# A fused decoder layer on one core: the first batch's start taken apart by groups, and tables of places of its own for the first and the last batch

## The chip, the cores and the metric

One core of one Trainium2 chip. The metric is the time of the whole program in device microseconds, the median of several runs. Every time below is in microseconds (us) unless it says ns.

## What is computed

```python
x = x + attention(layernorm(x), Wv, bv, Wo, bo)        # q = k = v = layernorm(x) @ Wv.T + bv, 16 heads of 32
x = x + cross_attention(ctx, layernorm(x), b, seq_len) # keys, values: halves of ctx; key bias b, mask by seq_len
x = x + ffn(layernorm(x), w_gate, w_up, w_down)        # silu(gate) * up, int32 weights / 127, hidden 1536
```

x is 8 batches of 512 tokens by 512 numbers, float32, and so is the output. Softmax takes the maximum of each row of scores first.

## The kernel before

The 16 heads form four groups `g` of four heads. Everything is written as one list of steps, made by `layout` (L161 to L296), that all five engines walk in the same order; each engine takes from it the instructions that are its own. A step has a slot: a batch has 64 slots of self-attention (SA), 40 of the stretch between (MID) and 64 of cross-attention (CA), together 168 (`sa_slot`, `ca_slot`), and a slot holds one unit, that is one head's 128 by 512 block of scores. Tables of numbers at L50 to L90 say at which slot, from the start of its group, each step stands. All batches use the same tables.

- `maxima`: TensorE (PE) computes a block of scores into `score_a` (L742), VectorE (DVE) takes its row maxima (L1089). After the 16 blocks of a group, `shift` transposes the maxima on PE (L748), `shift_row` has ScalarE (ACT) round them and send them by DMA into a row of `q_stack` (L915, L919). `probs`: PE computes the block again, transposed, with that row taken off (`score_b`, L758), ACT takes the exponential (L942). The maxima run ahead of the exponentials (`LEAD`, and `LATE` for the first CA blocks).
- `values` multiplies by the values (L776, L770). GpSimd (POOL) adds up the exponentials of a group: `sum_first` (L1201), `sum_third` (L1225), `sum_last` (L1218). In a group marked `"n"` in `SUMS` there is no third addition, the last one (L1215) adds in place, and `denom` on PE (L790) multiplies two tiles by ones instead of one. Then come `divide` (L1104, L1108) and `fold` (ACT L971, DVE L1113), `out_proj` (L818) and `out_add`, the second layernorm (`stats`, `rstd`, `scale`, `norm` L701, `norm_lo` L1065), and `queries`, whose DMAs on SyncE's queue (SP) place the normalized tile in `q_stack` for the CA maxima. In CA, `back_d` and `back_o` take the place of the projection.
- `q_stack` and `k_stack` hold the operands of the scores in two float16 parts. `stack_proj` fills them for SA: for each group three DMAs for `k_stack` and three for `q_stack` (`fill_stack`, L576), 128 KB each. `keys` and `stack_keys` do it for CA. `PE work` in three banks is shared by all other matmuls.
- The FFN of a batch is put into the slots of the next one, from slot 27 on (`FIRST_FFN`), as far as a budget by `LEVELS` allows; the last 19 pieces of the last batch but one are held back to the very end of CA (`HOLD`). The last batch's FFN follows when all else is done. The integer weights of the FFN come in twelve loads: `weights` has SP issue one (L674, L677), `to_half` has ACT turn it into float16 (L994), in the slots 3 + 7c and 9 + 7c of the first batch.

The first batch begins with a list of its own (`first`, L283 to L295). SP issues the loads (L590 to L611). ACT and DVE split the weights `wv` in two parts (L863, L1001), the four tiles are normalized and transposed, and each tile is projected over all 512 columns by 12 matmuls (`proj`, L713), gets its bias (L1072), is transposed (`proj_t`, L723) and split in two parts (ACT L906, DVE L1078). Only when this is done for all tiles does `stack_proj` of the four groups go out: 12 DMAs on SP's queue, 12 on ACT's. Then `tables` builds the mask rows on DVE (nine small operations, L1008 to L1022), and the maxima begin.

## Time and profile before

| | us |
|---|---|
| median of 3 runs (lowest, highest) | 1746.39 (1745.24, 1749.97) |
| the profiled execution, its own time | 1746.59 |
| its span, first to last instruction | 1744.8 |
| PE busy over the span | 1624.6 (93%) |
| POOL, DVE, ACT busy over the span | 1149.6, 1205.2, 989.2 |
| mean granted clock of TensorE | 0.974 |

The profile covers one execution. The time lies 1.79 above the span, for what comes ahead of the first instruction and behind the last one. The engines walk the list in order, so an engine that waits at one step holds back all of its own steps behind it.

### The profile page before, as it was taken

The numbers are of one execution on the slowest core, as the hardware profiler recorded it, in microseconds if no ns is written. First come the engines' busy times: TensorE is split into PE (matmuls) and PEld (weight loads), VectorE is DVE, ScalarE is ACT, GpSimd is POOL, SyncE is SP. The second block draws the span as 40 slices with busy tenths as digits, with TensorE's granted clock in tenths as the row PEclk, the third lists the DMA queues.
The fourth block names the chain that finished last, engine by engine and source line by source line (L and its number), as shares of the span: only waits on it lengthen the run. The fifth ranks groups of instructions, "written<-read, shape, count | busy, mean of one in ns | idle before, by whom it ended". The sixth has DMA issues, their size and how long they took to land.

```text
span 1744.8 us, 34369 instructions
## 1 busy us (share of the span) xinstructions
PE 1624.6 (93%) x13184; PEld 874.8 (50%) x13184; DVE 1205.2 (69%) x2203; ACT 989.2 (57%) x1903; POOL 1149.6 (66%) x810
## 2 busy tenths in 40 slices
PE   4876999999999999999999999999999999999899
PEld 2232435564465545654465644655456544654366
DVE  4766658685777768686687767776686857777142
ACT  2573667546663567636674566735676356745532
POOL 0482589647893598917896478935989278955931
PEclk9786999999999999999999999999999999999899
DMA  6633062103412034111421034120441123210000
GB/s 167 164 125 99 10 119 63 48 22 55 123 36 52 9 73 124 46 31 29 106 78 45 17 55 125 33 59 1 80 117 46 32 37 74 72 45 16 1 13 25
DMA packets 109397, 107.84 MB, mean 62 GB/s; under 512 B 38297, under 2 KB 87833, under 8 KB 108209
## 3 DMA queue, kind: packets, MB, share of 16 engines
q1 hardware_dynamic: 105458, 103.80, 24.1%
q10 hardware_dynamic: 3776, 1.84, 0.8%
q8 instruction: 105, 1.72, 0.4%
q14 instruction: 58, 0.48, 0.1%
HBM read 46.58 MB, written 8.41 MB: 32 GB/s over the span
## 4 chain that ended last, share of the span: by engine, by line
PE 74%; DVE 11%; issue 4%; ACT 4%; POOL 3%; DMA 2%; SPq 1%; ACTq 0%; DVEq 0%; POOLq 0%
PE work L835 17%; PE score_a L742 11%; PE score_b L758 10%; PE work L853 7%; PE attn L770 6%; PE attn L776 6%; DVE negmax L1089 5%; PE work L818 5%; PE work L713 4%; PE work L790 4%; DVE work L1104 2%; ACT probs L942 2%; PE work L701 2%; POOL acc L1218 1%; DVE actT L1065 1%
## 5 line engine op out<-in xcount | busy, mean ns | idle before, releaser
L1089 DVE TENSOR_REDUCE negmax<-score_a 128x1 f32<-128x512 f32 x1024 | 674.6, 683 | 275.4 <-PE score_a L742 271.2
L942 ACT ACTIVATE probs<-score_b 128x512 f32<-128x512 f32 x1024 | 585.2, 597 | 321.7 <-PE score_b L758 299.8
L742 PE MATMUL score_a<-k_stack,q_stack 99*128 99x512 f16 (+1 forms) x1024 | 397.3, 396 | 56.0 <-DVE negmax L1089 37.0
L758 PE MATMUL score_b<-q_stack,k_stack 100*128 100x512 f16 (+1 forms) x1024 | 392.0, 387 | 26.3 <-ACT probs L942 22.7
L1201 POOL TENSOR_TENSOR acc<-probs 128x1024 f32<-128x1024 f32 x128 | 300.0, 2366 | 118.1 <-PE work L790 96.5
L1241 POOL TENSOR_TENSOR hid<-hraw,hid 128x256 f16<-128x256 f32 x192 | 129.1, 673 | 207.0 <-ACT hid L988 207.0
L1225 POOL TENSOR_TENSOR acc<-acc,probs 128x1024 f32<-128x1024 f32 x112 | 263.2, 2363 | 0.0
L1218 POOL TENSOR_TENSOR acc<-acc,probs 128x1024 f32<-128x1024 f32 x112 | 261.8, 2360 | 0.0
L742 PEld LDWEIGHTS score_a<-k_stack,q_stack 99*128 99x128 f16 (+1 forms) x1024 | 100.1, 98 | 261.9 <-DVE negmax L1089 145.6
L835 PE MATMUL work<-x3T,wg 128*128 128x256 f16 x1536 | 200.2, 273 | 4.3 <-DVE actT L1065 4.3
L835 PE MATMUL work<-x3T,wu 128*128 128x256 f16 x1536 | 200.0, 273 | 0.0
L853 PE MATMUL work<-wd,hid 128*128 128x512 f16 x768 | 183.6, 379 | 0.0
L835 PEld LDWEIGHTS work<-x3T,wg 128*128 128x128 f16 x1536 | 148.5, 98 | 55.4 <-DVE actT L1065 10.5
L835 PEld LDWEIGHTS work<-x3T,wu 128*128 128x128 f16 x1536 | 149.6, 98 | 39.7 <-issue 2.0
L758 PEld LDWEIGHTS score_b<-q_stack,k_stack 100*128 100x128 f16 (+1 forms) x1024 | 99.9, 98 | 133.7 <-ACT probs L942 62.4
L1145 DVE SCALAR_TENSOR_TENSOR th<-th,work 128x256 f32<-128x256 f32 x192 | 79.8, 416 | 115.0 <-ACT th L983 115.0
L1179 POOL TENSOR_TENSOR rs<-moment,powers 128x1 f32<-128x1 f32 (+2 forms) x56 | 37.2, 665 | 148.9 <-DVE moment L1057 148.9
L776 PE MATMUL attn<-probs,v_self 128*32 128x128 f32 x4096 | 129.1, 279 | 0.0
L897 ACT ACTIVATE xn<-res,off,rs 128x512 f32<-128x512 f32 x64 | 67.6, 1070 | 104.0 <-POOL off L1187 104.0
L770 PE MATMUL attn<-probs,v_ctx 128*32 128x512 f32 x1024 | 126.3, 612 | 0.0
L776 PEld LDWEIGHTS attn<-probs,v_self 128*32 128x32 f32 x4096 | 113.0, 138 | 24.6 <-issue 18.3
L1104 DVE RECIPROCAL work<-work 128x128 f32<-128x128 f32 x128 | 115.5, 936 | 7.2 <-PE work L790 7.2
(83 smaller groups left out, 1699.7 us busy)
## 6 DMA issues: line engine op xcount, KB each, us to landing
k_stack<-pqT SPq DMA_DIRECT2D x192, 128.0 KB
q_stack<-pqT SPq DMA_DIRECT2D x84, 128.0 KB
xin<-in_x SPq DMA_DIRECT2D x32, 256.0 KB, 7.6
res<-in_x SPq DMA_DIRECT2D x8, 1024.0 KB, 5.2
v_ctx<-in_ctx SPq DMA_DIRECT2D x8, 1024.0 KB, 6.2
keyT<-in_ctx_kT SPq DMA_DIRECT2D x32, 256.0 KB, 3.2
out<-res SPq DMA_DIRECT2D x32, 256.0 KB, 2.3
q_stack<-actT SPq DMA_DIRECT2D x96, 64.0 KB
```

The lines of the kernel that those rows point to most:

```text
L742: nc.tensor.matmul(score_a[:, n % 2, :], q_stack[0:K_MAX[x_], g, j, P * t:P * (t + 1)], k_stack[0:K_MAX[x_], g, j, :], start=True, stop=Tr ...
L758: nc.tensor.matmul(score_b[:, n % 2, :], k_stack[0:rows, g, j, P * kt:P * (kt + 1)], q_stack[0:rows, g, j, :], start=True, stop=True).then ...
L770: last = nc.tensor.matmul(attn[DH * j:DH * (j + 1), :], head_values(x_, kt, g, j), probs[:, kt, j, :], start=kt == 0, stop=kt == T - 1)
L776: last = nc.tensor.matmul(attn[DH * i:DH * (i + 1), P * j:P * (j + 1)], head_values(x_, kt, g, j), probs[:, kt, j, P * i:P * (i + 1)], sta ...
L835: last = nc.tensor.matmul(bank_of(key)[:, HALF * half:HALF * (half + 1)], wt[:, k, P * m:P * (m + 1)], x3T[:, a, k, HALF * hf:HALF * (hf + ...
L853: last = nc.tensor.matmul(bank_of(key), hid[:, a, m, P * tt:P * (tt + 1)], wd[:, m, :], start=m == 0 and a == 0, stop=m == MH - 1 and a == 1)
L942: nc.scalar.activation(probs[:, kt, j, :], score_b[:, n % 2, :], ACT.Exp, scale=(1.0 / (SP_ * SP_ * DH ** 0.5), 1.0 / CA_SCORE)[x_]).then_ ...
L1089: nc.vector.tensor_reduce(negmax[:, g % 2, T * j + t:T * j + t + 1], score_a[:, n % 2, :], AX_X, ALU.max, negate=True).then_inc(max_done, 1)
L1104: nc.vector.reciprocal(part, part).then_inc(inverted, 1)
L1201: nc.gpsimd.tensor_tensor(acc[:, j:j + 2], probs[:, 0, j:j + 2], probs[:, 1, j:j + 2], ALU.add).then_inc(sums, 1)
L1218: nc.gpsimd.tensor_tensor(acc[:, j:j + 2], acc[:, j:j + 2], probs[:, 3, j:j + 2], ALU.add).then_inc(sums, 1)
L1225: nc.gpsimd.tensor_tensor(acc[:, j:j + 2], acc[:, j:j + 2], probs[:, 2, j:j + 2], ALU.add).then_inc(third_added, 1)
```

## The change

Seven things are changed.

1. The tables become a dictionary `PLACES` with slightly other numbers for the six middle batches; `FIRST` holds those of batch 0 and `LAST` those of batch 7 (`places(b)`).
2. In batch 0 the columns of group 0 go first: for each tile a step `lead` projects its 128 columns alone (12 matmuls of 128 columns), one `lead_add`, `lead_t` and `lead_lo` treat all four tiles at once, and `stack_proj` of group 0 goes out. The other 384 columns follow (`proj` from `own_groups(0)`), those of tile 3 behind the first maxima.
3. `stack_proj` of group 1 stands three slots into the maxima, those of groups 2 and 3 at the slots 0 and 7 (`STACK_AT`).
4. `tables` stands right behind the split of `wv` on DVE. Its four small loads and the four rows of `k_stack` are issued by ACT's queue instead of SP's, and `weight_v` no longer waits for constants.
5. The weight loads are issued by ACT (`load_weights`), and `to_half` goes to slots 9, 15, 23, 31 and so on to 95.
6. The first `shift` stands one slot earlier, ahead of the seventeenth block of maxima.
7. `back_r` on DVE waits for the `back_o` bank of the group before, which its engine has passed already.

```diff
-LEAD = {SA: 22, CA: 30}
-LATE = 3
-DENOM = {SA: (24, 24, 24, 23), CA: (25, 23, 24, 24)}
-DIVIDE = (24, 27, 25, 23)
-EVAC = (17, 17, 17, 18)
-SUMS = {SA: "nppp", CA: "pppp"}
+PLACES = {
+    "SUMS": {SA: "nppp", CA: "pppp"},
+    "LATE": 3,
+    "DENOM": {SA: (24, 24, 24, 22), CA: (22, 23, 23, 24)},
+    "DIVIDE": (24, 28, 26, 23),
+    "EVAC": (17, 18, 20, 19),
...
+FIRST = dict(PLACES, **{
+    "SUMS": {SA: "ppnp", CA: "pppp"},
+    "LATE": 0,
+    "DENOM": {SA: (23, 23, 24, 22), CA: (22, 21, 22, 24)},
+    "DIVIDE": (25, 27, 25, 24),
+    "STATS2": (39, 40, 38, 34),
+    "NORM2": (47, 43, 45, 39),
+    "KEYS_AT": (4, 15, 25, 33),
+    "PROJ_AT": (13, 17, 21, 31),
...
+LAST = dict(PLACES, **{
+    "DENOM": {SA: (24, 24, 24, 22), CA: (24, 23, 24, 26)},
...
-LEVELS = (240, 310, 285, 300, 210, 290, 275, 225, 220)
+LEVELS = (235, 310, 285, 300, 210, 295, 275, 225, 220)
-HOLD, HOLD_AT = 19, -4
+STACK_AT = (0, 7)
+TO_HALF = (9, 15, 23, 31, 39, 47, 55, 63, 71, 79, 87, 95)
+HOLD, HOLD_AT = 20, -5
...
-                at = max_slot(b, x, MAX_LAST[x][g]) + 1
+                at = max_slot(p, b, x, MAX_LAST[x][g]) + (0 if (b, x, g) == (0, SA, 0) else 1)
...
+    at = min(slots)
+    for k in range(KD):
+        put(at + k // 2, OTHER, ("proj", 0, T - 1, k))
+    put(at + 2, OTHER, ("proj_add", 0, T - 1), ("proj_t", 0, T - 2), ("proj_lo", 0, T - 2))
+    put(at + 3, OTHER, ("proj_t", 0, T - 1), ("proj_lo", 0, T - 1), ("stack_proj", 0, 1))
+    for g in (2, 3):
+        put(sa_slot(0, STACK_AT[g - 2]), AFTER, ("stack_proj", 0, g))
+
+    put(sa_slot(0, TO_HALF[0] - 6), OTHER, ("load_weights", 0))
     for c in range(MH):
-        put(sa_slot(0, 3 + 7 * c), OTHER, ("weights", c))
-        put(sa_slot(0, 9 + 7 * c), OTHER, ("to_half", c))
+        if c + 1 < MH:
+            put(sa_slot(0, TO_HALF[c]), OTHER, ("load_weights", c + 1))
+        put(sa_slot(0, TO_HALF[c]), OTHER, ("to_half", c))
...
+    first += [("weight_v",), ("tables",), ("scale", 1, 0, 0), ("scale", 1, 0, 1), ("norm", 1, 0, 0), ("scale", 1, 0, 2),
+              ("norm", 1, 0, 1), ("norm_lo", 1, 0, 0), ("scale", 1, 0, 3), ("lead", 0), ("norm", 1, 0, 2),
+              ("norm_lo", 1, 0, 1), ("lead", 1), ("norm", 1, 0, 3), ("norm_lo", 1, 0, 2), ("norm_lo", 1, 0, 3),
+              ("lead", 2), ("lead", 3), ("weight_o",), ("lead_add",), ("lead_t",), ("lead_lo",), ("stack_proj", 0, 0),
+              ("weight_o_lo",)]
+    for t in (0, 1, 2):
         first += [("proj", 0, t, k) for k in range(KD)] + [("proj_add", 0, t)]
+        if t:
+            first += [("proj_t", 0, t - 1), ("proj_lo", 0, t - 1)]
...
+                            last = nc.tensor.matmul(bank_of(("lead",))[:, P * t:P * (t + 1)],
+                                                    actT[:, a, k, P * t:P * (t + 1)], wv[:, c, k, 0:P],
+                                                    start=k == 0 and n == 0, stop=k == KD - 1 and n == 2)
...
+            act.dma_start(pos8, positions.broadcast_to([B, S])).then_inc(tables_in, 16)
+            act.dma_start(bias8, key_bias.rearrange("(o d) -> o d", o=1).broadcast_to([B, S])).then_inc(tables_in, 16)
...
+                elif kind == "load_weights":
+                    c = step[1]
+                    need(act, w_int, c - 1)
+                    src, k = divmod(c, KD)
+                    if src < 2:
+                        act.dma_start(w_raw[:, c % 2], (wgT, wuT)[src][P * k:P * (k + 1), :]
+                                      ).then_inc(wraw_in[c % 2], 16)
```

How the order moves at three places. First PE's start, before: four projections of 512 columns in turn (L713), and then seventeen blocks of maxima (L742) ahead of the first `shift` (L748).

```order
L701 MATMUL work<-ident,xin 128x128 x12
L713 MATMUL work<-wv,actT 128x512 x12
L701 MATMUL work<-ident,xin 128x128 x4
L713 MATMUL work<-wv,actT 128x512 x12
L723 MATMUL work<-ident,v_self 128x128 x4
L713 MATMUL work<-wv,actT 128x512 x12
L723 MATMUL work<-ident,v_self 128x128 x4
L713 MATMUL work<-wv,actT 128x512 x12
L723 MATMUL work<-ident,v_self 128x128 x8
L742 MATMUL score_a<-k_stack,q_stack 128x512 x17
L748 MATMUL work<-ident,negmax 16x128
```

PE's start in the changed kernel. L773 is `lead`, L782 `lead_t`, L792 and L802 `proj` and `proj_t`, L821 the maxima, L761 the transposes of the layernorm.

```order
L773 MATMUL work<-wv,actT 128x128 x12
L761 MATMUL work<-ident,xin 128x128 x4
L773 MATMUL work<-wv,actT 128x128 x24
L782 MATMUL work<-ident,v_self 128x128 x4
L792 MATMUL work<-wv,actT 128x384 x24
L802 MATMUL work<-ident,v_self 128x128 x3
L792 MATMUL work<-wv,actT 128x384 x12
L802 MATMUL work<-ident,v_self 128x128 x3
L821 MATMUL score_a<-k_stack,q_stack 128x512
L792 MATMUL work<-wv,actT 128x384 x6
L821 MATMUL score_a<-k_stack,q_stack 128x512
L792 MATMUL work<-wv,actT 128x384 x6
```

Group 0's columns now come ahead of the other three groups', and the projection of tile 3 stands between the first three blocks of maxima.

Second PE in MID of batch 0, before: L790 is `denom` of SA's group 3, L818 `out_proj` of group 3, L742 the CA maxima, L701 the transposes of the tiles 2 and 3.

```order
L742 MATMUL score_a<-k_stack,q_stack 128x512
L790 MATMUL work<-acc,ones 32x512 x4
L742 MATMUL score_a<-k_stack,q_stack 128x512
L701 MATMUL work<-ident,xn 128x128 x4
L742 MATMUL score_a<-k_stack,q_stack 128x512 x7
L818 MATMUL work<-wo,actT 128x512 x6
L742 MATMUL score_a<-k_stack,q_stack 128x512
L818 MATMUL work<-wo,actT 128x512 x6
```

The same place now, with the same steps at L869, L821, L761 and L897.

```order
L869 MATMUL work<-acc,ones 32x512 x4
L821 MATMUL score_a<-k_stack,q_stack 128x512 x4
L761 MATMUL work<-ident,xn 128x128 x4
L821 MATMUL score_a<-k_stack,q_stack 128x512 x2
L897 MATMUL work<-wo,actT 128x512 x6
L821 MATMUL score_a<-k_stack,q_stack 128x512
L897 MATMUL work<-wo,actT 128x512 x6
```

Six CA blocks stand ahead of the projection of group 3 instead of nine, and none ahead of the last sums.

Third ACT behind the first exponential (L1031) of the changed kernel: the rows of the groups 2 and 3 (L657) and the weight loads (L1084) are now issued between exponentials; before there was no DMA issue on ACT here but the shift rows.

```order
L1031 ACTIVATE probs<-score_b 128x512
L657 DMA q_stack<-pqT 32x4x512 x3
L1031 ACTIVATE probs<-score_b 128x512 x3
L1084 DMA hid<-in_wgT 128x1536
L1031 ACTIVATE probs<-score_b 128x512
L1065 ACTIVATE keyT<-keyT 128x512
L1067 ACTIVATE pqT<-keyT 128x512
L1031 ACTIVATE probs<-score_b 128x512 x3
L657 DMA q_stack<-pqT 32x4x512 x3
```

Six DMAs of the groups 2 and 3 moved from ahead of the first exponential to between the first eight, and twelve weight loads came from SP.

## Rows read from the trace of the kernel before

**Rows 1.** Windows: length, busy time of each engine (instructions), granted clock, DMA share, GB/s

```profile
41.00:57.00 16.00, 13.78 (x25) 2.40 (x24) 14.52 (x23) 0.27 (x1) 0.00 (x0) 0.50 0.99 132
...
57.00:138.40 81.40, 66.83 (x697) 30.74 (x695) 50.50 (x88) 61.14 (x99) 63.63 (x39) 0.88 0.45 142
138.40:174.10 35.70, 22.25 (x59) 6.35 (x59) 27.15 (x44) 9.45 (x11) 1.73 (x6) 0.64 0.36 102
...
848.61:1051.07 202.46, 195.25 (x1646) 108.21 (x1645) 148.34 (x274) 119.49 (x235) 142.55 (x101) 1.00 0.25 59
1457.01:1744.80 287.79, 267.45 (x2124) 153.62 (x2122) 159.58 (x309) 141.37 (x287) 172.75 (x133) 0.98 0.13 35
```

**Rows 2.** Timeline of the start: start, duration, engine, line, count, idle before and releaser

```profile
10.56 1.91 ACT L863 ACTIVATE wv<-probs 128x2048 f16<-128x2048 f32 x1 [8.55 <-DMA probs<-in_wvT]
...
13.26 2.29 DVE L1001 SCALAR_TENSOR_TENSOR wv<-probs,wv 128x2048 f16<-128x2048 f32 x1 [2.43 <-DMA lens_i<-in_lens]
...
21.11 2.76 PE L713 MATMUL work<-wv,actT 128*128 128x512 f16 x12 [0.35 <-DVE v_self L1072]
...
23.71 0.60 PE L723 MATMUL work<-ident,v_self 128*128 128x128 f32 x4
...
32.31 0.69 DVE L1078 SCALAR_TENSOR_TENSOR pqT<-work,pqT 128x512 f16<-128x512 f32 x1 [0.50 <-ACT pqT L906]
32.92 0.13 DVE L1008 CAST probs<-probs 8x1 f32<-8x1 int32 x1
...
33.03 8.46 ACTq L579 DMA_DIRECT2D q_stack<-pqT  x12
...
35.92 0.17 DVE L1022 TENSOR_SCALAR gate<-gate 128x8 f32<-128x8 f32 x1
...
40.61 1.04 PE L742 MATMUL score_a<-k_stack,q_stack 96*128 96x512 f16 x2 [8.97 <-DMA q_stack<-pqT]
...
41.26 11.04 DVE L1089 TENSOR_REDUCE negmax<-score_a 128x1 f32<-128x512 f32 x16 [5.17 <-PE score_a L742]
...
52.45 0.37 PE L748 MATMUL work<-ident,negmax 128*16 128x128 f32 x1
...
56.69 0.61 PE L758 MATMUL score_b<-q_stack,k_stack 97*128 97x512 f16 x1
```

**Rows 3.** Windows: the four us behind the first maximum

```profile
41.00:45.00 4.00, 3.27 (x7) 0.52 (x5) 3.53 (x6) 0.00 (x0) 0.00 (x0) 0.50 1.15 147
```

**Rows 4.** Timeline of SP's queue: the first weight load, and a later one

```profile
56.95 0.59 SPq L674 DMA_DIRECT2D hid<-in_wgT  x1
...
113.13 0.33 SPq L674 DMA_DIRECT2D hid<-in_wuT  x1
```

**Rows 5.** Timeline of POOL near the end of SA in batch 0

```profile
122.06 0.56 POOL L1179 TENSOR_TENSOR rs<-moment,powers 128x1 f32<-128x1 f32 x1 [4.71 <-DVE moment L1057]
```

**Rows 6.** Timeline of MID in batch 0, from group 3's division to the first CA shift

```profile
145.39 0.70 DVE L1108 TENSOR_TENSOR work<-attn_raw,work 128x512 f32<-128x512 f32 x1
...
146.24 1.48 ACT L994 ACTIVATE wd<-hid 128x1536 f16<-128x1536 int32 x1 [4.16 <-DMA hid<-in_wdT]
...
147.62 0.58 ACT L971 ACTIVATE actT<-work 128x512 f16<-128x512 f32 x1
...
149.41 0.61 PE L742 MATMUL score_a<-k_stack,q_stack 99*128 99x512 f16 x1 [1.47 <-DMA q_stack<-actT]
...
171.34 0.42 PE L748 MATMUL work<-ident,negmax 128*16 128x128 f32 x1
```

**Rows 7.** Timeline of PE in CA of batch 0, around the second sums

```profile
217.69 0.88 PE L758 MATMUL score_b<-q_stack,k_stack 100*128 100x512 f16 x2 [0.62 <-ACT probs L942]
219.54 1.10 PE L758 MATMUL score_b<-q_stack,k_stack 100*128 100x512 f16 x2 [0.97 <-ACT probs L942]
221.20 1.93 PE L790 MATMUL work<-acc,ones 128*32 128x512 f32 x8 [0.56 <-POOL acc L1218]
```

**Rows 8.** Timeline of PE in a middle batch: its longest wait

```profile
948.90 0.39 PE L742 MATMUL score_a<-k_stack,q_stack 99*128 99x512 f16 x1 [1.38 <-DVE negmax L1089]
```

More of the change, by code:

```diff
@@ L169, in layout @@
     for b in range(B):
+        p = places(b)
         for x in (SA, CA):
@@ L305, in claim_of @@
     kind = step[0]
-    if kind in ("shift", "norm", "proj_t", "back_d", "back_o", "denom"):
+    if kind in ("shift", "norm", "proj_t", "back_d", "back_o", "denom", "lead_t"):
         return step
+    if step == ("lead", 0):
+        return ("lead",)
     if kind in ("proj", "out_proj", "gate_up") and step[-1] == 0:
@@ L321, in release_of @@
         return ("denom", step[1], SA, step[2])
-    ends = {"proj_add": "proj", "proj_lo": "proj_t", "shift_row": "shift", "back_r": "back_d", "back_add": "back_o",
+    ends = {"lead_add": "lead", "lead_lo": "lead_t", "proj_add": "proj", "proj_lo": "proj_t", "shift_row": "shift", "back_r": "back_d", "back_add": "back_o",
             "out_add": "out_proj", "silu": "gate_up", "den_copy": "denom", "down_add": "down"}
@@ L558, in normalized, with own_groups, sums_of @@
             return xin[:, t, :] if ln == 1 else xn[:, t % 2, :]
-        THIRDS = {"d": HG, "p": HG // 2, "n": 0}
+        def own_groups(b):
+            return range(1 if b == 0 else 0, G)
+        def sums_of(u):
+            return places(u // (2 * G))["SUMS"][u // G % 2][u % G]
         def thirds(u):
-            return sum(THIRDS[SUMS[v // G % 2][v % G]] for v in range(u))
+            return sum(2 for v in range(u) if sums_of(v) == "p")
         def head_values(x_, kt, g, j):
```

296 lines of the change are left out of this document (173 added, 123 removed).

## The prediction

> **What bounds the kernel now.** I read the windows first, cut at the places where the work changes its kind, then the timeline of the start and of the first batch, and last the waits of one middle batch.
>
> A middle batch takes 202.46 us, in 195.25 of which PE is busy, at full granted clock [rows 1]. PE bounds it, and there are 7.2 us of idle time that any order could take out. The last batch with its own FFN has 20.3 us of such time in 287.79. The first batch is another case: no FFN runs beside it. From 57.00 to 138.40 (its SA) PE is busy for 66.83 of 81.40 us at a mean clock of 0.88, ACT for 61.14 and POOL for 63.63; in the MID that follows PE has only 22.25 of 35.70 at 0.64 [rows 1]. No engine is full there, so the order of the steps and the waits between engines set the time. Ahead of it, nothing is exponentiated until 56.69 [rows 2]. The change works mostly in these first 243 us.
>
> The start is a chain. The weights `wv` land and ACT splits them up to 12.47, DVE starts its half at 13.26, released by a constant that it doesn't need, the projections follow one another, the last split ends at 33.00, the 24 row DMAs go out from 33.03, PE gets group 0's rows at 40.61 after 8.97 us idle, DVE takes 16 maxima without a gap in 11.04, and the first `score_b` is at 56.69 [rows 2].
>
> **The start, -3.5.** DVE can begin with `wv` at about 12.5 and end at 14.8. Then `tables` stands in its way: nine operations, from 32.92 to 36.09, 3.2 us [rows 2], which ran beside the row DMAs before and now lie on the path. So the first `norm_lo` ends at 18.0 + 0.7 = 18.7. Each `lead` has 12 matmuls of 128 columns; 12 of 512 take 2.76 [rows 2], a quarter is 0.7, and no run shows the small form, so its bounds are 0.7 and 2.76. I take 1.1, near the lower end, since four transposes of 128 columns take 0.60 [rows 2]. From 18.7: lead 0, transposes of tile 2, lead 1, transposes of tile 3, ACT (0.6 as in a split of this size), `norm_lo` (0.7), lead 3, that is 1.1 + 0.6 + 1.1 + 0.6 + 0.6 + 0.7 + 1.1 = 5.8, to 24.5. `lead_add`, `lead_t`, ACT and `lead_lo` add 0.7 + 0.6 + 0.6 + 0.7, with 0.1 for handing over: group 0's rows go out at 27.2, 5.8 earlier. They took 33.03 to 40.6, 7.5 us, and I keep that, to 34.8; at the 147 GB/s of [rows 3] six DMAs of 128 KB need 5.3 at least. The 24 + 12 projection matmuls of 384 columns run meanwhile on PE, and DVE has the rest of `wo` (2.3) and five passes of about 0.55; both are through by about 33.5.
>
> Into the sixteen maxima now come one bias pass and two splits of 384 columns (1.7) and some 0.5 of waiting for the two projection pieces on PE. So they end at 34.8 + 0.6 + 11.0 + 2.2 = 48.6 instead of 52.3. From there to the first `score_b` nothing gets shorter: 23 blocks of maxima stand ahead of it before and after, and it began 4.4 after the sixteenth. That gives -3.6; I take -3.5, with the ends -6.5 (rows by the 5.3, small matmuls at 0.7) and +1 (rows of group 1 late, small matmuls at full price). The shift row's own DMA, behind other traffic before, is not the price, since PE would have come to `score_b` at the same moment.
>
> One thing is in the order and not in the sum. PE idled until 40.61 and the granted clock then stayed at 0.50, the 1.2 GHz level, from 41.00 to 57.00 [rows 1]. In the changed start PE has little idle time ahead of the maxima. The maxima are paced by DVE at 0.69 each whatever the clock. Behind them a unit has two score matmuls, 0.43 apart at this clock (two take 1.04, one 0.61 [rows 2]), so 0.86 instead of DVE's 0.69 for the first eight units, 1.4 together. The Trainium skill (TensorE: Matmul & The Clock Gate, "What's actually happening") says that the clock goes by how busy PE has been; by it the start would win these 1.4 as well and stand at -4.9, inside the ends.
>
> **SA of batch 0, 0.** ACT gets six row DMAs between the first exponentials, at 8.46 / 12 = 0.7 each [rows 2], and nine weight loads at 0.59 to 0.33 [rows 4], about 4.2 + 4 = 8.2 us, and one `to_half` less. It has 20.3 idle of 81.40 [rows 1], which can take most of it, not all: I count 2 to 3 on the path. Against that, moving `"n"` from group 0 to group 2 fills a gap on POOL and frees two additions later, but POOL already idled 4.71 at 122.06 waiting for DVE [rows 5], so I give it 1, and the steps placed anew for these units the other 1 to 2. Ends -5 and +6.
>
> **MID of batch 0, -5.** Three waits lie in one line here. The division of group 3 ends at 146.09, but ACT stands in `to_half`, waiting 4.16 for a weight load, and folds only at 147.62: 1.5. PE then waits 1.47 for `queries` rows of a maximum that stands ahead of `out_proj` [rows 6]. And three of the nine maxima ahead of it move behind it, at 0.69 on DVE: 2.1. Together 5.1. The first CA shift at 171.34 [rows 6] follows `out_proj` through the layernorm of tile 3. Twenty-two maxima and four DVE passes, at 0.69 each 18.0 us, then stand between; from 149.8 - 5.1 = 144.7 they end at 162.7, ahead of 171.3 - 5.1, so DVE doesn't take the gain back. Ends -7.5 and -1.
>
> The weight load's wait is where a rule speaks against the change. The load came late because SP issued it behind `queries` steps that waited. The Trainium skill (DMA: Bandwidth & Descriptors, "Issuing engines are not separate DMA queues") says that transfers started by different engines share the same DMA engines, and that a second issuing engine saves only issue time. By that rule alone the 1.5 would stay, and the sum would be 1.5 higher. It speaks of transfers that are ready to go; here it is the order behind waits on SP that is changed.
>
> **CA of batch 0, -1.5.** The sums of group 0 are multiplied at slot 22 instead of 25, so POOL can begin group 1's earlier. In this stretch PE waits 0.62, 0.97 and 0.56 for ACT and for POOL's sums [rows 7]; I take 1.5 of these 2.15. Against it the rows of batch 1's group 0 go out six slots later, four slots ahead of their first use. Seven DMAs at up to 0.7 and their landing fill that time. The new wait of `back_r` is for a release by its own engine and costs nothing. Ends -3.5 and +3.
>
> **The middle batches, -2; the last, -0.5.** Some forty numbers change, most by one or two slots. The longest wait of a middle batch is 1.38 before a CA maximum [rows 8]. The last SA sums go one slot ahead of those maxima, and the CA sums of group 0 three slots; evacuations come later. I take a quarter of 1.38 for each of six batches. The ends are the whole of it won or lost each time, -8 and +8. In the last batch the numbers differ by one or two slots as well and one FFN piece more is held back: -0.5, ends -2.5 and +2.
>
> **Sum.** 3.5 + 0 + 5 + 1.5 + 2 + 0.5 = 12.5 earlier. From the profiled execution's own 1746.59 (span 1744.8 and 1.79 around it) that is 1734.1; the median of the runs, 1746.39, is 0.2 lower. I say **1734**.
>
> **Rivals.**
> - *ACT becomes the bound of batch 0* (slower). All added issues fall on the path: six at 0.7 and twelve at 0.5, 10.2 us, and the loads and exponentials pushed back keep MID's 5 from being won. With the start's -3.5 and nothing else that is 1746.6 + 10.2 - 3.5 = 1753.3. For it: ACT's idle time is all waiting on PE, which itself waits for ACT in part. Against: 20.3 us of idle, and `to_half` stands in wider steps. It decides once ACT's added time exceeds that idle time. 0.05.
> - *The middle batches lose.* The new places add a wait like the 1.38 in each of six: +8.3 instead of -2, so 1744.4. For it: later evacuations hold back the next group's values. Against: only small moves. 0.12.
> - *Group 2's rows come too late.* ACT issues them behind the first exponential, for maxima ten slots on; 2 for issue and 5.3 for transfer leave almost nothing of ten slots at 0.86. A wait of 2, the same once more for group 3, and no gain at the start beyond 2: 1739 to 1740. 0.08.
> - *The middle batches win the whole 1.38.* 8.3 instead of 2, so 1727.8. 0.10.
>
> **How the numbers follow.** The forecast has 0.65. A measurement of this kernel can tell about 0.3%, 5.2 us, from no change. Faster by more than that holds for the forecast, the third and the fourth rival: 0.83. The second rival is the same: 0.12. The first is slower: 0.05. The terms' ends hardly come all together; the range goes from below the fourth rival, 1724, to 1744, near the second, and leaves out the first and half of the second.
>
> **What would show it.** Right: rows of group 0 issued near 27, the first `score_b` near 53, no weight wait of ACT in MID, batch 0's first CA shift some 8.5 earlier than 171.34, a batch 1 that starts 10 earlier, and a middle period of 202 or a little less. Wrong in the first step: the first `score_b` after 56. Wrong in the second: ACT full and PE waiting for it from 57 on. The forecast falls if the middle period rises above 203 or if batch 0's gain is gone by batch 1's first shift.

## The result and the profile after

The changed kernel takes 1739.85 us (median of 7 runs, 1738.4 to 1742.99) against 1745.24 (7 runs beside it): ratio 0.9972, interval 0.996 to 0.9985. It is faster, by 5.4 us in the medians and 0.28% in the ratio, which is just at the bound of 0.3% (5.2 us) that the prediction named, and 5.9 above the forecast. Its profiled execution took 1742.99 (span 1741.1), 3.1 above its own median, and that of the kernel before 1.4 above its own. What follows compares these two spans, so some 1.8 of the stretches below belongs to this one execution.

The best ruler for such a schedule is the moment at which ACT issues each `shift_row`, eight in a batch: the same step in both kernels, between the maxima and the exponentials of a group. The timeline of ACT's queue gives them; the table has the distances, and those of e13, the best variant of the experiments.

| stretch | before | changed | e13 | forecast | measured |
|---|---|---|---|---|---|
| to group 0's row in batch 0 | 53.16 | 51.25 | 49.72 | -3.5 | -1.9 |
| to group 3's row (SA) | 53.73 | 62.81 | 56.04 | 0 | **+9.1** |
| to the first CA row (end of SA, MID) | 65.27 | 60.83 | 58.38 | -5 | -4.4 |
| to batch 1's first row (CA) | 71.50 | 74.94 | 71.36 | -1.5 | **+3.4** |
| to batch 7's first row (six batches) | 1213.62 | 1207.45 | 1207.63 | -2 | -6.2 |
| to the end | 287.52 | 283.82 | 283.47 | -0.5 | -3.7 |

Batch 0 and its start were to win 10 and lost 6.2; the later batches were to win 2.5 and won 9.9. The sign that the prediction named for its own fall is there: batch 0's gain is gone by batch 1's first shift (row at 249.83, 243.66 before). The windows of the changed kernel, cut as in [rows 1] (busy time, instructions, granted clock, DMA share, GB/s):

```profile
41.00:57.00 16.00, 12.48 (x26) 2.45 (x24) 13.87 (x22) 1.35 (x3) 0.00 (x0) 0.54 0.52 75
57.00:138.40 81.40, 63.52 (x622) 29.09 (x621) 47.58 (x81) 57.75 (x95) 59.95 (x37) 0.81 0.52 137
...
852.40:1053.90 201.50, 196.28 (x1650) 108.25 (x1648) 149.44 (x275) 120.07 (x237) 143.47 (x101) 1.00 0.25 59
```

In 57 to 138.4 every engine does less than before in the same time (PE 63.5 against 66.8, ACT 57.8 against 61.1) and the mean clock is 0.81 instead of 0.88. No engine became the bound; all wait together. Where, the timeline of PE shows:

```profile
70.57 0.39 PE L837 MATMUL score_b<-q_stack,k_stack 97*128 97x512 f16 x1 [0.42 <-ACT probs L1031]
...
78.25 0.61 PE L837 MATMUL score_b<-q_stack,k_stack 97*128 97x512 f16 x1 [6.58 <-DMA q_stack<-shift_row]
...
106.89 1.61 PE L869 MATMUL work<-acc,ones 128*32 128x512 f32 x8 [2.00 <-POOL acc L1328]
...
230.45 0.61 PE L821 MATMUL score_a<-k_stack,q_stack 96*128 96x512 f16 x1 [3.40 <-DMA q_stack<-pqT]
```

At 78.25 PE has stood 6.58 for the shift row of group 1, and its matmul now takes 0.61 instead of 0.39: the clock has fallen as well. The row was issued at 69.29, so it needed 8.9 to land. The view of its line says that this is one of a kind, since the median of the 64 rows is 1.6:

```profile
DMA to landing us min/median/max: 1.6/1.6/8.9
```

What it stood behind is in the timelines of the two queues just before it:

```profile
63.05 1.90 ACTq L657 DMA_DIRECT2D q_stack<-pqT  x3
65.05 0.57 ACTq L1084 DMA_DIRECT2D hid<-in_wgT  x1
69.29 0.58 ACTq L1010 DMA_DIRECT2D q_stack<-shift_row  x1
...
78.00 1.48 ACT L1095 ACTIVATE wg<-hid 128x1536 f16<-128x1536 int32 x1 [4.75 <-DMA hid<-in_wgT]
```

```profile
63.76 2.41 SPq L668 DMA_DIRECT2D xin<-in_x  x4
66.21 1.84 SPq L657 DMA_DIRECT2D k_stack<-pqT  x3
```

Group 3's rows for both stacks (6 x 128 KB), the next batch's input (1 MB), a weight load (768 KB) and a load of keys (256 KB, at 63.12) were all issued in the six us ahead of it, 2.75 MB together. Windows of the changed kernel, with the DMA share and GB/s as the last two numbers:

```profile
57.00:66.00 9.00, 8.28 (x44) 2.69 (x46) 5.64 (x9) 6.00 (x12) 4.07 (x3) 0.50 0.59 169
66.00:79.00 13.00, 5.92 (x60) 2.40 (x53) 4.37 (x7) 7.04 (x12) 12.02 (x6) 0.76 1.05 244
```

From 66 to 79 the DMA engines are full at 244 GB/s and PE is busy for 5.92 of 13 us. In the kernel before, the 24 row DMAs were over at the start and the 1 MB was issued at 57.6 to 59.5. Its shift row stood behind keys and one weight load, 1 MB in all, and landed in 3.1; PE waited 0.82 for it:

```profile
66.21 0.59 SPq L593 DMA_DIRECT2D keyT<-in_ctx_kT  x1
66.84 0.59 SPq L674 DMA_DIRECT2D hid<-in_wgT  x1
68.39 0.54 ACTq L919 DMA_DIRECT2D q_stack<-shift_row  x1
...
71.55 0.39 PE L758 MATMUL score_b<-q_stack,k_stack 97*128 97x512 f16 x1 [0.82 <-DMA q_stack<-shift_row]
```

The loss of SA lies mainly there: from the second row to the third it is 5.7, from the first to the second 2.8, from the third to the fourth 0.6.

The start: ACT's split of `wv` began at 11.50 instead of 10.56, and the small matmuls cost more than I took. The later landing is not shown to be the change's work: in e4 (below), whose start is that of the kernel before, the split began at 11.90, and in the sixteen traces with the changed start it begins anywhere from 11.15 to 13.20.

```profile
18.73 1.28 DVE L1166 SCALAR_TENSOR_TENSOR actT<-work,actT 128x512 f16<-128x512 f32 x2
...
19.56 1.44 PE L773 MATMUL work<-wv,actT 128*128 128x128 f16 x12 [3.37 <-DVE actT L1166]
20.79 1.06 PE L761 MATMUL work<-ident,xin 128*128 128x128 f32 x4
...
29.14 1.29 SPq L657 DMA_DIRECT2D k_stack<-pqT  x2
...
36.48 0.39 PE L821 MATMUL score_a<-k_stack,q_stack 96*128 96x512 f16 x1 [1.76 <-DMA q_stack<-pqT]
...
50.55 0.37 PE L827 MATMUL work<-ident,negmax 128*16 128x128 f32 x1 [0.88 <-DVE negmax L1204]
...
55.32 0.63 PE L837 MATMUL score_b<-q_stack,k_stack 97*128 97x512 f16 x1
```

The rows went out at 29.1 (forecast 27.2), and the first `score_b` began at 55.32 (forecast near 53; 56.69 before), 1.4 earlier. MID is shorter. The weight split that ACT waited 4.16 for now runs without a wait:

```profile
150.84 1.49 ACT L1095 ACTIVATE wd<-hid 128x1536 f16<-128x1536 int32 x1
```

### The profile page after: what moved, and what is told of

It is laid out like the page before. It is cut to its first block, busy times and chain, and to the rows that moved or that the text cites. A ratio compares the mean times of both kernels' runs of the same rounds, so it can differ in the third digit from the quotient of the medians.

```text
span 1741.1 us, 34502 instructions
## 1 busy us (share of the span) xinstructions
PE 1627.0 (93%) x13232; PEld 879.1 (50%) x13232; DVE 1207.5 (69%) x2205; ACT 986.2 (57%) x1904; POOL 1149.1 (66%) x810
## 4 chain that ended last, share of the span: by engine, by line
PE 76%; DVE 11%; issue 5%; ACT 3%; DMA 2%; POOL 2%; ACTq 1%; SPq 0%; DVEq 0%; POOLq 0%
PE work L914 17%; PE score_a L821 12%; PE score_b L837 11%; PE attn L849 7%; PE work L932 7%; PE attn L855 6%; DVE negmax L1204 5%; PE work L792 4%; PE work L897 4%; PE work L869 4%; DVE work L1213 2%; ACT probs L1031 2%; PE work L761 2%; DVE actT L1166 1%; DMA q_stack<-shift_row 1%
## 5 line engine op out<-in xcount | busy, mean ns | idle before, releaser
L1031 ACT ACTIVATE probs<-score_b 128x512 f32<-128x512 f32 x1024 | 589.7, 599 | 356.6 <-PE score_b L837 334.3
L821 PE MATMUL score_a<-k_stack,q_stack 99*128 99x512 f16 (+1 forms) x1024 | 398.7, 397 | 49.2 <-DVE negmax L1204 37.1
L821 PEld LDWEIGHTS score_a<-k_stack,q_stack 99*128 99x128 f16 (+1 forms) x1024 | 100.3, 98 | 256.5 <-DVE negmax L1204 147.0
L855 PEld LDWEIGHTS attn<-probs,v_self 128*32 128x32 f32 x4096 | 114.8, 139 | 27.2 <-issue 24.6
```

Source lines behind the costliest of these rows:

```text
L821: nc.tensor.matmul(score_a[:, n % 2, :], q_stack[0:K_MAX[x_], g, j, P * t:P * (t + 1)], k_stack[0:K_MAX[x_], g, j, :], start=True, stop=Tr ...
L855: last = nc.tensor.matmul(attn[DH * i:DH * (i + 1), P * j:P * (j + 1)], head_values(x_, kt, g, j), probs[:, kt, j, P * i:P * (i + 1)], sta ...
L1031: nc.scalar.activation(probs[:, kt, j, :], score_b[:, n % 2, :], ACT.Exp, scale=(1.0 / (SP_ * SP_ * DH ** 0.5), 1.0 / CA_SCORE)[x_]).then_ ...
```

## Experiments

All were timed beside the kernel before, which took 1744.3 to 1745.9 (medians) in the four sets. A "row wait" is PE's wait for the shift row of group 1, "SA stretch" the distance from the first to the fourth shift row of batch 0. The code of batch 0 is the same in e9, e11 and e12, and their SA stretches are 58.8, 56.5 and 55.9: up to 3 us in this stretch differ from one execution to the next, so the smaller effects are read from the waits and not from the sum. The first shift row spreads too: 50.4 to 52.6 in the six kernels with the changed start (changed, e1, e2, e3, e5, e6), 53.16 and 55.01 in the two with the old one.

### First set: four parts alone

**e1**, the weights back to SP's queue:

```diff
-                elif kind == "load_weights":     # in ACT's program
+                elif kind == "load_weights":     # in SP's program, sp.dma_start
```

> The changed kernel with the twelve weight loads issued by SP's queue again, at the same slots. Queue theory: in the changed kernel the shift row of group 1 (issued at 69.3 us) landed 8.9 us later because it stood behind 768 KB of weights on ACT's own queue. Then here it lands within 4 us, the wait of 6.6 us of score_b ahead of group 1 is gone, shift rows 2 and 3 come 5 to 6 us earlier, and the end is 4 to 6 us earlier than the changed kernel's (about 1735). Traffic theory: the row was late because all transfers together (rows of groups 2 and 3, weights, the next batch's x) fill the DMA engines whatever the queue. Then it still takes over 7 us, and the time stays at 1740.

1737.25 (1735.17 to 1737.84), ratio 0.9955 [0.9941, 0.997]. Row wait 4.5 instead of 6.6, SA stretch 59.95. The row still takes 6.8 to land, more than the queue theory's 4; the second load, which SP issues at 67.26 instead of 65.05, is still ahead of it. And the wait for weights in MID is back:

```profile
142.41 1.48 ACT L1095 ACTIVATE wd<-hid 128x1536 f16<-128x1536 int32 x1 [3.13 <-DMA hid<-in_wdT]
```

The MID stretch is 59.22 all the same, not longer than the changed kernel's 60.83.

**e2**, the load behind the row in ACT's queue:

```diff
-            put(sa_slot(0, TO_HALF[c]), OTHER, ("load_weights", c + 1))
+            put(sa_slot(0, TO_HALF[c] + 3), OTHER, ("load_weights", c + 1))
```

> The changed kernel with every weight load but the first issued by ACT three slots later, so that the second one stands behind the shift row of group 1 on the same queue instead of ahead of it. Same queue, same bytes. Queue theory: the row lands within 5 us (only group 3's three row DMAs are still ahead of it on the queue), and the end is 3 to 5 us earlier. Traffic theory: the row lands after 7 us or more, time about 1740.

1738.34 (1735.81 to 1740.2), ratio 0.9964 [0.9951, 0.9977]. Row wait 3.1 instead of 6.6, landing 6.3 instead of 8.9, so the 768 KB in front of the row counted as well. But ACT now waits 3.0 for those weights: the late traffic is paid for by another step.

**e3**, the last projection of batch 1 where it was:

```diff
-    "PROJ_AT": (13, 17, 21, 31),
+    "PROJ_AT": (13, 17, 21, 25),
```

> The changed kernel with the projection of batch 1's tile 3 at CA slot 25 instead of 31 in batch 0, so that stack_proj of batch 1's group 0 goes out at slot 32 and not 38. If the late rows are the price in CA of batch 0, the wait of 3.4 us at 230.45 is gone and batch 1's first shift comes 3 to 4 us earlier, the end about 3 us. Rival: the six slots were moved because PE and DVE were the bound there, and the same time is lost in other waits: no change over 1 us.

1735.52 (1735.18 to 1736.08), ratio 0.9948 [0.9933, 0.9963]. The CA stretch is 71.31 instead of 74.94, and the wait of 3.40 at 230.45 is gone. That is the whole loss of CA, but the stretch is then only 0.2 shorter than before (71.50), not 1.5. PE still waits for POOL's sums there, as in e9:

```profile
215.67 1.07 PE L869 MATMUL work<-acc,ones 128*32 128x512 f32 x8 [1.44 <-POOL acc L1328]
```

In the changed kernel the rows of batch 1's group 0 went out only from 222.78, in e3 from 214.88.

**e4**, the kernel before with the new numbers for batches 1 to 7 alone:

```diff
+def places(b):
+    return OLD if b == 0 else LAST if b == B - 1 else PLACES
...
-LEVELS = (240, 310, 285, 300, 210, 290, 275, 225, 220)
+LEVELS = (235, 310, 285, 300, 210, 295, 275, 225, 220)
```

> The kernel before with the new numbers for batches 1 to 7 (and LEVELS and HOLD) only; batch 0 stays as it was. If the two traces add up, the middle batches win 6.2 us and the last one 3.7, and the time is 9 to 10 us below the kernel before, 1735 to 1736, faster than the whole change. Rival: what the middle batches won was only time that batch 0 had lost to them (the FFN budget starts over each batch), then it wins 4 at most.

1736.49 (1734.05 to 1738.43), ratio 0.9953 [0.9936, 0.997]: 8.1 faster than before, 3.4 faster than the whole change. From batch 1's first shift row on its span is 9.7 shorter. So the part of the change that works on batch 0 made it slower.

### Second set: what fills the DMA engines (all with e3's edit)

**e5**, group 3's rows behind the shift row:

```diff
-STACK_AT = (0, 7)
+STACK_AT = (0, 14)
```

> Two edits in the changed kernel: the last tile's projection of batch 1 back at step 25 (as in e3, 1735.52), and the rows of group 3 sent 14 slots into the first phase instead of 7, so that they are issued behind the shift row of group 1. Theory traffic: that shift row (8.91 us from issue to landing in the changed kernel) is late because some 2 MB are on their way when it is issued, group 3's rows among them; without them the row's wait of TensorE falls from 5.9 us to under 4, the stretch between the first and the fourth shift row of batch 0 (62.2 us in e3) is 1.5 to 3 us shorter, and the kernel takes 1732.5 to 1734. Rival order of the queues: only what stands ahead of the row in its own queue matters; the weight load of 768 KB stays there, so the wait stays at 5.5 to 6 and the time at 1735.5. Third possibility: group 3's rows now come late for its own scores; then a wait for them of 1 us or more stands at about slot 26 and the time is 1736 or more.

1737.84 (1732.23 to 1738.36), ratio 0.9958 [0.9943, 0.9972]. Row wait 5.2 against e3's 5.9, landing 7.5 against 8.2. The expectation missed, and the edit did only half of what it says: ACT's three DMAs moved behind the row (issued at 70.29), SP's three did not, as SP was free to issue them early:

```profile
65.74 2.19 SPq L657 DMA_DIRECT2D k_stack<-pqT  x3
...
72.00 2.16 ACTq L657 DMA_DIRECT2D q_stack<-pqT  x3
```

So 384 KB left the way of the row, and took 0.7 of its wait along. The input, the weights and the other three rows were still in front of it.

**e6**, the 1 MB of input later:

```diff
-            put(sa_slot(b, 5), OTHER, ("load_ordered", b + 1))
+            put(sa_slot(b, 5 if b else 20), OTHER, ("load_ordered", b + 1))
```

> The changed kernel with the last tile's projection of batch 1 at step 25 (as in e3, 1735.52) and the 1 MB load of the next batch's input (issued 63.76, in the middle of the rows) 20 slots into the first phase instead of 5. Theory traffic: 1 MB at the 221 to 249 GB/s shown there is 4.2 to 4.7 us of all queues; taken out of the way of the shift row of group 1, TensorE's wait for it falls from 5.9 to 1.5 to 3 us and the kernel takes 1731.5 to 1733. Rival order of the queues: the load is in SP's queue and the row in ScalarE's, so nothing changes: wait 5.5 to 6, time 1735.5. Third: the load meets the next shift row instead, which then lands late; then the stretch from the second to the third shift row grows by what the first one loses.

1732.43 (1732.16 to 1732.94), ratio 0.9935 [0.9923, 0.9948]: 3.1 below e3, row wait 1.9, landing 4.3 against 8.2, SA stretch 58.50 against 62.15. The moved load is in SP's queue, the row in ACT's, so it is not the order within a queue.

**e7**, `tables` out of the start:

```diff
-    first += [("weight_v",), ("tables",), ("scale", 1, 0, 0), ...
+    first += [("weight_v",), ("scale", 1, 0, 0), ...
...
-              ("weight_o_lo",)]
+              ("tables",), ("weight_o_lo",)]
```

> The changed kernel with the last tile's projection of batch 1 at step 25 (as in e3, 1735.52) and VectorE's tables (15.65 to 18.82, 3.2 us) put behind the first group's rows instead of ahead of the first tile's scaling. Theory start chain: VectorE is what the first tiles wait for, so the first scores and the first shift row (50.92 in e3) come 1 to 3 us earlier and the kernel takes 1732.5 to 1734.5. Rival: the chain waits for the weights (wv landed at 11.5 and is scaled by ScalarE behind it) and TensorE, the tables lie in a gap of VectorE: shift row 50.5 to 51, time 1735.5. Rival 2: an earlier start is lost at the shift row of group 1, which waits for transfers that then start earlier as well but end no earlier: first shift row 1 to 3 us earlier, second one 0 to 1.

1733.61 (1733.1 to 1737.56), ratio 0.9947 [0.9932, 0.9962]. First shift row at 48.90 instead of 50.92: the tables stood on the path with some 2.0 of their 3.2 in this pair. The row wait is 6.6 (5.9 in e3), so the second row comes 1.8 earlier, not less than 1 as rival 2 had it.

**e8**, e1, e3, e5, e6 and e7 together:

> The edits of e1 (weights sent by SP's queue), e3, e5, e6 and e7 together in the changed kernel. If traffic in front of the shift row of group 1 is the cause of what batch 0 lost, its wait is 2 us or less here, the stretch from first to fourth shift row is back at 54 to 57 us (53.7 before, 62.8 changed), and the kernel takes 1727 to 1731, which beats both. If the stretch stays above 59 us the cause is in the new places of batch 0's steps, not in the transfers, and the time is 1732 to 1735.

1733.54 (1730.81 to 1738.4), ratio 0.9945 [0.9929, 0.996]. Row wait 0.6 for group 1, but 1.3 for group 2, behind the input that now comes there. The SA stretch is 57.0, as the traffic theory has it, but the time is that of the other theory. MID is 60.90 against e6's 58.41, with the weights on SP's queue and ACT's wait for them back (4.26). From the first CA row to batch 1 it lost another 2.2 to e6 in code that is the same: the granted clock fell to 0.50 in the middle of it, where e6 kept it at 1.00. Windows of e8, then of e6, which reaches the same steps some 2 us later:

```profile
218.00:222.00 4.00, 3.67 (x17) 0.70 (x17) 0.00 (x0) 1.37 (x3) 4.00 (x3) 0.50 0.89 119
```

```profile
218.00:222.00 4.00, 2.94 (x24) 0.72 (x20) 0.00 (x0) 2.65 (x5) 3.37 (x2) 1.00 1.16 152
```

### Third set: each table of numbers

**e9**, the three edits that helped (e3, e6, e7):

> The changed kernel with the three edits that each helped alone: the last projection tile of batch 1 at step 25 (e3), the 1 MB input load of batch 0 at slot 20 (e6, -3.1 on e3) and the tables behind the first group's rows (e7, -1.9 on e3). If the gains add: 1730.5 (1729.5 to 1731.5), first shift row at 48.5 to 49.5, batch 1's first shift row at 237 to 238.5. If the earlier start only waits longer at the shift row of group 1: 1732 to 1733 and that row's wait of TensorE back at 3.5 us or more.

1730.25 (1726.79 to 1731.13), ratio 0.9912 [0.9896, 0.9929]. The gains add. The other three are e9 with one table undone.

**e10**, batch 0 on the old numbers:

```diff
-    return FIRST if b == 0 else LAST if b == B - 1 else PLACES
+    return OLD if b == 0 else LAST if b == B - 1 else PLACES
```

> e9 with batch 0 on the numbers of the kernel before, everything else kept (transfers, leads, ScalarE's weight loads). Theory A, the own places of batch 0 are right for it and the loss in its first phase was transfers alone: 2 to 5 us slower than e9 (1732.5 to 1735.5), most of it between the fourth shift row and the second half (the waits of the out-projection and the fold). Theory B, the own places cost the first phase what it lost beside the transfers (58.5 us from first to fourth shift row in e6, 53.7 before): that stretch is 54 to 56 us here and the kernel is 0 to 3 us faster than e9.

1733.68 (1729.62 to 1735.49), ratio 0.9935 [0.992, 0.995], but its profiled span is 1727.8 against e9's 1729.1, and batch 1 begins at 237.43 against 237.88. The two kernels' runs overlap; whether batch 0's own places win anything is not settled by this. SA stretch 56.65, inside the spread of e9's code: the old numbers do not bring back 53.7, which speaks against theory B. One thing they do: the shift row of group 1 lands in 1.7 and PE does not wait for it. With the keys of group 0 at slot 7, SP had sent all twelve `k_stack` rows by 47.5; with the keys at slot 4 the last three go out behind the keys, at 61.9 in e9, in front of the row.

**e11**, batches 1 to 6 on the old numbers (`... else LAST if b == B - 1 else OLD`):

> e9 with batches 1 to 6 on the numbers of the kernel before. If their 1.0 us a batch (202.5 to 201.5 from shift row to shift row) is from these numbers: the period is back at 202.4 to 202.5 and the time 5.5 to 6 us above e9. If it is from the levels that set the FFN's pieces (which stay changed here) or from the released banks: less than 2 us above e9.

1734.09 (1733.4 to 1736.89), ratio 0.9944 [0.9929, 0.9958]. The period is 202.41 instead of 201.63, and the kernel 3.8 slower. The numbers are worth 0.78 a batch. The old period is 202.66, so 0.25 is left; one batch of 203.46 in the kernel before makes up most of it, and the levels of the FFN and the released banks are not told apart.

**e12**, batch 7 and the held pieces as before (`FIRST if b == 0 else OLD if b == B - 1 else PLACES`, `HOLD, HOLD_AT = 19, -4`):

> e9 with batch 7 and the held pieces on the numbers of the kernel before. If the last batch's 3.7 us (1457.3 to the end: 287.5 before, 283.8 changed) is from its own places and the 20 held pieces: 3 to 4 us above e9, with TensorE's wait for the sum of the second phase's first group back at about 2.2 us. If it is from the work that the middle batches hand over: under 1 us above e9.

1734.0 (1732.87 to 1735.3), ratio 0.994 [0.9925, 0.9955]: 3.8 slower than e9, and batch 7's part is 287.59 instead of 283.59. The wait named is back in e12's timeline of PE (in the kernel before it was 2.25; in the changed one it is 0.15):

```profile
1609.91 1.94 PE L882 MATMUL work<-acc,ones 128*32 128x512 f32 x8 [2.24 <-POOL acc L1341]
```

### Fourth set: what was left of the SA stretch

Each of these four runs is e9 and the edits named. With the input moved, e9's stretch was still 5.1 longer than before. One slot of it (0.9) is no loss: the first row goes out one slot earlier. In the kernel before, the clock is at its lower level when the first `score_b` begins (56.69) and rises 6.1 later. In the changed kernel it rises 11.0 later. The timeline of ACT in e9 has the reason, three row DMAs of group 2 that ACT issues between two exponentials:

```profile
54.13 0.60 ACT L1031 ACTIVATE probs<-score_b 128x512 f32<-128x512 f32 x1 [4.77 <-PE score_b L837]
54.14 1.89 ACTq L657 DMA_DIRECT2D q_stack<-pqT  x3
56.08 1.08 ACT L1031 ACTIVATE probs<-score_b 128x512 f32<-128x512 f32 x2 [1.35 <-PE score_b L837]
```

**e13**, group 2's rows into the 4.77 that ACT idles ahead of the first exponential:

```diff
-STACK_AT = (0, 7)
+STACK_AT = (-5, 7)
```

> e9 (1730.25) with the rows of group 2 sent 5 slots ahead of the first exponential instead of behind it. In the changed kernel ScalarE issues three of their transfers from 56.00 to 57.89, between the first and the second exponential; TensorE then idles 0.50, and the granted clock rises to full only 10.7 us after the first second-pass score matmul (5.8 us in the kernel before, whose TensorE was not interrupted there). Theory clock: without the issues TensorE runs on from the first of these scores and the clock rises 3 to 5 us earlier relative to it; the stretch from first to fourth shift row is 2 to 3 us shorter than e9's and the kernel takes 1727.5 to 1729. Rival: the clock does not depend on so short a gap (or the keys' two ScalarE passes at 60.6 make another gap), it rises 10 us after the first score as before, and the time is 1730 to 1731.

1728.77 (1727.01 to 1731.97), ratio 0.991 [0.9895, 0.9925]; SA stretch 56.04 against 58.84. The first `score_b` is at 53.46 in e9 and at 53.79 in e13. Windows of e9:

```profile
54.00:57.00 3.00, 2.50 (x7) 0.49 (x6) 2.47 (x4) 1.52 (x3) 0.00 (x0) 0.50 0.39 117
57.00:60.00 3.00, 3.00 (x8) 0.69 (x6) 1.88 (x3) 2.50 (x6) 0.00 (x0) 0.50 0.58 158
60.00:63.00 3.00, 2.78 (x10) 0.72 (x13) 2.12 (x4) 1.57 (x3) 2.92 (x2) 0.50 0.57 170
63.00:66.00 3.00, 3.00 (x67) 2.44 (x60) 0.19 (x2) 2.46 (x3) 3.00 (x3) 0.76 0.91 224
```

and of e13:

```profile
54.00:57.00 3.00, 3.00 (x8) 0.89 (x8) 2.48 (x4) 1.79 (x3) 0.00 (x0) 0.50 0.00 0
57.00:60.00 3.00, 2.44 (x7) 0.53 (x5) 2.66 (x5) 2.69 (x5) 0.27 (x1) 0.72 0.66 186
60.00:63.00 3.00, 2.81 (x57) 1.74 (x61) 1.59 (x3) 1.68 (x4) 3.00 (x2) 1.00 0.53 141
```

In e13 PE runs through the first scores without a gap, and the full clock is granted 4.9 after the first one, not 11.0. The rise is as expected, and from the first to the second shift row it takes 16.39, against 18.0 to 18.7 in the changed kernel, e6, e9, e11 and e12: 1.6 or more (e14 below, with the same early rise, takes 17.48, only 0.5 less). Behind the second row these runs differ by more than that (e12 makes up for its late rise by the fourth). The timed runs show 1.5, and their ranges overlap with e9's. So the mechanism is shown, and its worth in the whole is not measured well.

**e14**, e13's edit and the keys of group 0 at the old slot (`"KEYS_AT": (7, ...)` for `(4, ...)`):

> e13 and, besides, the keys of batch 0's group 0 at slot 7, the place of the kernel before, instead of 4, where ScalarE's two passes (60.58 to 61.86) made TensorE wait 0.22 in the same half-clock stretch. Theory clock: with both interruptions gone, TensorE is fully busy for the first 6 us of second-pass scores as in the kernel before, the clock rises 5.5 to 6.5 us after the first of them, and the kernel takes 1727 to 1728.5. Rival: as e13, 1730 to 1731, with the rise 10 us or more after it.

1731.81 (1730.15 to 1733.46), ratio 0.9922 [0.9905, 0.9939]. The clock rises 5.0 after the first score, as in e13, so the keys' passes had not held it back. e10 says the same from the other side: with the keys at slot 7, the only gap of PE behind its first `score_b` is the one below, and the rise comes 12.5 after.

```profile
57.36 0.61 PE L850 MATMUL score_b<-q_stack,k_stack 97*128 97x512 f16 x1 [0.50 <-ACT probs L1044]
```

The shift row of group 1 lands in 1.8, as in e10. But in e14 PE waits for POOL ahead of group 0's denominators, as in none of the runs before it:

```profile
83.21 1.94 PE L869 MATMUL work<-acc,ones 128*32 128x512 f32 x8 [3.53 <-POOL acc L1328]
```

So the new place of the keys saves a wait at the sums and costs one at the row; the two runs do not settle which weighs more. In this run the first shift row was late too (52.84). The input landed 0.8 later than in e13, and then POOL took 2.34 for a step that takes it 0.20 in e13, while ACT waited 2.42 for it:

```profile
13.67 2.34 POOL L1299 TENSOR_TENSOR off<-moment,rs 128x4 f32<-128x4 f32 x1
...
16.04 1.52 ACT L983 ACTIVATE xin<-xin,off,rs 128x512 f32<-128x512 f32 x2 [2.42 <-POOL off L1299]
```

The code of this stretch is e13's, so that is the execution and not the edit.

**e15**, e9 with batch 0's sums in the old order (`"nppp"` for `"ppnp"`):

> e9 with the kinds of sums of batch 0's first phase as before (the one group whose last part is not summed on GpSimd is the first again, not the third). In the changed kernel, e3, e6 and e9 TensorE waits 2.0 us for GpSimd's sum ahead of group 1's denominators (106.89), GpSimd being busy without a gap from 86 to 106; in the kernel before and in e10 that wait is not there. Theory: GpSimd became the bound of this stretch by that exchange, and without it the wait goes and the kernel takes 1728 to 1729.5. Rival: TensorE catches up before the middle section anyhow, or the first group's own sum now waits: 1730 to 1731.

1738.16 (1734.82 to 1738.45), ratio 0.9957 [0.9942, 0.9972]: 7.9 slower than e9 by the medians, 3.8 by the spans. The wait of 2.0 at group 1's denominators goes, and one of 1.2 stands at group 0's; the first shift rows of group 2 and of CA come 2.6 and 3.5 later. The theory is wrong: that wait was the cheaper place for POOL's load.

**e16**, e9 with e14's, e15's and e1's edits:

> All of it: e9 with e14's two edits, e15's and the weights sent by SP's queue (e1), so that ScalarE issues in batch 0's first phase only the rows of group 3. If the remaining loss of that phase is ScalarE's issues, the clock and GpSimd's sums together: first to fourth shift row 54 us or less (53.7 before, 62.8 changed, 58.8 e9), time 1726 to 1728. If weights from SP bring back the wait of the middle section: that section above 60 us, time 1729 to 1731.

1736.0 (1730.34 to 1736.71), ratio 0.9942 [0.9924, 0.996]. The shift row of group 0 is 2.3 late (a weight load, issued freely by SP at 44.8, and rows are in front of it), SA stretch 58.9, MID 62.2. After e14 and e15 this is no news.

## Why the prediction was wrong, step by step

- **SA of batch 0: 0 forecast, +9.1 measured. This is the step that failed.** I counted what the moved DMAs cost ACT to issue and not where their bytes go. The row DMAs of groups 2 and 3 used to be sent in one block ahead of everything; now group 3's meet the input and the weights in front of a 1.6 us transfer that PE needs at once. Shown: with the input out of the way the wait falls from 5.9 to 1.9 (e6), and the stretch is 55.9 to 58.8 in four profiles instead of 62.2 to 62.9 in three. Then the issues themselves: not their sum was the price, but that three of them stop the exponentials at the lower clock, which then rises 11.0 and not 4.9 after the first score, some 1.6 (e13). e13's stretch less the shifted slot is 1.4 above the old one; the row wait left in it is 2.3 against 0.8, and it is gone where SP sends the last `k_stack` rows early (e10, e14). The term's upper end, +6, didn't hold the result either.
- **CA of batch 0: -1.5 forecast, +3.4 measured.** I had the place: "four slots ahead of their first use. Seven DMAs at up to 0.7 and their landing fill that time." The landing took more than that, PE waited 3.40, and the clock fell behind the wait. It lies just outside the term's end of +3. One number undoes it (e3), and what is left is -0.2: the 1.5 of waits for ACT and POOL that I counted as won did not go away either.
- **The start: -3.5 forecast, -1.9 measured at the first shift row, -1.4 at the first `score_b`, where the term ended.** The mechanism is right. The weights came 0.9 later, inside the spread of that load. Counted from ACT's split of `wv`, the first `score_b` comes 43.3 to 43.8 later in the six kernels with the changed start and 46.1 to 46.7 in the two with the old one, so about 2.9 is won. Of the terms, the small matmuls were too low: twelve at 1.44 instead of 1.1, four transposes at 1.06 instead of 0.6. In e7, where PE does not wait for the tables ahead of them, the later ones take 0.84; the granted clock reads 1.00 in both, and the reason is open. The tables, taken as 3.2 on the path, cost some 2.0 (e7).
- **The clock in the start.** The granted clock fell to 0.50 at 42 to 43 again, 1.2 GHz, though PE had little idle time ahead of the maxima: between 39 and 43 they kept it busy for 0.1 to 0.8 of each us. The Trainium skill (TensorE: Matmul & The Clock Gate, "What's actually happening") gave the start 1.4 more by how busy PE has been; that gain did not come, as PE was not busy where it was asked. In e13, where PE was kept busy from the first `score_b` on, the clock rose after 4.9 instead of 11.0, which agrees with the section.
- **MID: -5 forecast, -4.4 measured.** The size came near. The load's wait is gone, and it is back when SP issues the weights again (e1), so the order behind SP's waits was its cause. What the wait was worth is not shown: with it MID takes 59.2 to 62.2 (e1, e8, e16), without it 57.9 to 61.8 in nine profiles with the same places. That spread is also wider than the 0.6 between forecast and measurement, so the near hit is in part luck, and the three parts of the 5 are not told apart. The Trainium skill (DMA: Bandwidth & Descriptors, "Issuing engines are not separate DMA queues") did not decide MID, but it is exactly what e6 shows in SA: a load issued by SP held back a row issued by ACT. I used the rule for one term and should have asked it of every transfer that moved.
- **Middle batches: -2 forecast, -6.2 measured; the last: -0.5, -3.7.** Both mis-sized, and on the same side. I took a quarter of the longest wait for want of a row; the numbers are worth 0.78 a batch (e11). In the last batch they take away a wait of 2.25 for POOL's sums, which stood in the trace of before at 1623.36 and which I had not looked for.
- **The rivals.** The third (group 2's rows late, 1739 to 1740) gives the time that came, for another reason: the scores of groups 2 and 3 had their rows in time. The fourth was near for the middle batches and was outweighed by batch 0. The first did not happen, since ACT is less busy than before. That the time stands inside the range at all is luck: batch 0 was missed by 16.2 one way and the later batches by 7.4 the other.

What stays open: how much batch 0's own places win by themselves, what ACT's wait for weights in MID cost, and how much an earlier rise of the clock is worth in the whole. The version that beats both kernels is e13, at 1728.8: 0.9% below the kernel before, 0.6% below the changed one, by three numbers and the place of one step.

## What to carry to other kernels

When transfers leave a block at the start and are spread over the work, list for every small transfer on the path what is issued in the six us before it, in all queues, and divide the bytes by the rate that a full stretch shows. A DMA issue is cheap on an engine that idles and dear between two steps that feed TensorE, above all while TensorE is at its lower clock. Price a table of small moves batch by batch, with one table undone at a time, before calling the terms small.

## What the runs showed of the hardware

- The same 1.6 us transfer took 8.9 us behind 2.75 MB that two queues had issued in some six us, with the DMA engines at a share of 1.05 and 244 GB/s. Taking out 384 KB made TensorE's wait 0.7 shorter (e5), 768 KB 3.5 (e2), 1 MB 4.0 (e6).
- With one interruption of TensorE's work by 0.5 us at the lower clock the rise came 10.7 to 13.2 us after the first `score_b` (changed kernel, e1 to e3, e5 to e12, e15), without it 4.9 to 6.8 us after (e13, e14, e16, e4, the kernel before). Most of the first kind have a second gap, of 0.22; e10 has only the first.
- The same steps of CA ran at a granted clock of 0.50 in e8 (218 to 222) and at 1.00 in e6, where they come some 2 us later; e8's CA stretch is 2.2 us longer.
- The load of `wv`, issued at 2.6 us in sixteen traces, let ACT start at 11.15 to 13.20 us; issued at 3.8 in the two with the old start, at 10.56 and 11.90. The first shift row of one and the same start moved by 2.2 us (50.43 in e1, 52.62 in e2).
